# Attention scores on 64 rows of TensorE, causal masks on VectorE and GpSimd, the loop over sequences written out

**Trace summary.** How to read it: one execution, slowest core, us unless ns; L and a number is a source line. 1 busy time by engine, 2 the same in 40 slices (tenths; PEclk the granted TensorE clock), 3 DMA queues, 4 the chain that set the end, 5 groups by cost and what they waited for, 6 DMA issues and landing times.

```text
span 1529.5 us, 24767 instructions
## 1 busy us (share of the span) xinstructions
PE 1221.3 (80%) x8370; PEld 612.5 (40%) x8370; DVE 1005.2 (66%) x2361; ACT 790.5 (52%) x916; POOL 189.4 (12%) x239
## 2 busy tenths in 40 slices
PE   1795689888787897878977887878978789878877
PEld 1333234433443434524444344434335244454544
DVE  1675878786487847786567865877467875754522
ACT  1274275546454683647545574546736476453252
POOL 8103001210030100210012100301002010110000
PEclk8599799989998999989999899989999899978688
DMA  2000000000000000000000000000000000000000
GB/s 67 8 1 8 0 1 1 9 0 1 9 1 8 1 1 9 8 1 1 1 9 8 1 1 9 8 1 1 1 9 1 1 1 1 8 1 1 7 1 7
DMA packets 12652, 8.19 MB, mean 5 GB/s; under 512 B 1129, under 2 KB 12526, under 8 KB 12526
## 3 DMA queue, kind: packets, MB, share of 16 engines
q1 hardware_dynamic: 12526, 6.50, 1.5%
HBM read 4.40 MB, written 2.10 MB: 4 GB/s over the span
## 4 chain that ended last, share of the span: by engine, by line
PE 41%; DVE 23%; issue 19%; ACT 8%; DVEq 6%; POOL 3%; POOLq 0%; DMA 0%; ACTq 0%
DVE neg_max L846 10%; PE score L1076 9%; PE pv L1118 7%; PE wide L1157 7%; DVEq L745 6%; PE wide L1103 5%; PE score L1169 4%; ACT probs L697 3%; PE turn L984 2%; ACT k_t L681 2%; PE wide L1060 1%; DVE x L947 1%; PE score L1079 1%; ACT room L719 1%; DVE bn L760 1%
## 5 line engine op out<-in xcount | busy, mean ns | idle before, releaser
L846 DVE TENSOR_REDUCE neg_max<-score 128x1 f32<-128x512 f32 (+3 forms) x1024 | 562.6, 586 | 239.4 <-PE score L1079 162.8
L697 ACT ACTIVATE probs<-wide 128x1024 f32<-128x1024 f32 (+3 forms) x512 | 430.9, 863 | 372.2 <-PE wide L1103 197.1
L1076 PE MATMUL score<-k_t,q_t 128*128 128x512 bf16 (+3 forms) x1024 | 369.1, 377 | 173.6 <-DVE neg_max L846 119.7
L1076 PEld LDWEIGHTS score<-k_t,q_t 128*128 128x128 bf16 x1024 | 100.8, 100 | 502.0 <-DVE neg_max L846 348.6
L1103 PE MATMUL wide<-q_t,k_t 128*128 128x512 bf16 (+3 forms) x1024 | 283.4, 349 | 15.4 <-ACT probs L697 6.4
L1118 PE MATMUL pv<-probs,v_one 128*32 128x512 f32 (+3 forms) x2048 | 241.8, 545 | 1.0 <-ACT probs L697 0.8
L1103 PEld LDWEIGHTS wide<-q_t,k_t 128*128 128x128 bf16 x1024 | 97.0, 100 | 97.4 <-ACT probs L697 29.1
L687 ACT ACTIVATE q_t<-turn 128x1024 bf16<-128x1024 bf16 x64 | 65.4, 1022 | 95.7 <-PE turn L1090 95.6
L1079 PE MATMUL score<-mask_qk,id_b 128*128 128x128 bf16 x512 | 113.1, 226 | 0.0
L1106 PE MATMUL wide<-mask_kq,id_b 128*128 128x128 bf16 x512 | 105.1, 226 | 0.0
L1157 PE MATMUL wide<-att_t,wt 128*128 128x512 f32 x144 | 76.0, 669 | 12.0 <-ACT k_t L681 6.8
(11 more groups left out here) (156 smaller groups left out, 1408.5 us busy)
## 6 DMA issues: line engine op xcount, KB each, us to landing
x<-in_L_attn_z_dram SPq DMA_DIRECT2D x8, 256.0 KB, 2.9
out_dram<-x SPq DMA_DIRECT2D x8, 256.0 KB, 2.3
room<-in_L_ffn_e_l_dram SPq DMA_DIRECT2D x2, 256.0 KB
room<-in_L_ffn_e_up_dram SPq DMA_DIRECT2D x2, 128.0 KB
room<-in_L_ffn_e_w_dram SPq DMA_DIRECT2D x2, 128.0 KB
room<-in_L_ffn_e_l_dram SPq DMA_DIRECT2D x2, 128.0 KB
room<-in_L_ffn_e_down_dram SPq DMA_DIRECT2D x2, 128.0 KB
room<-in_L_attn_w_qkv_dram SPq DMA_DIRECT2D x1, 192.0 KB
```

Of the source, the lines that this page charges most:

```text
L697: nc.scalar.activation(probs[:, i % RING, 2 * half:2 * half + 2, c0:], wide[buf][:, :, c0:], ACT.Exp).then_inc(wide_free[buf], 1)
L846: nc.vector.tensor_reduce(neg_max[:, layer, qb, h:h + 1], score[buf][:, 0:width], AX.X, ALU.max, negate=True).then_inc(score_free, 1)
L1076: ins = nc.tensor.matmul(score[buf][:, 0:width], q_t[layer][:, h // 2, P * qb:P * (qb + 1)], k_t[layer][:, h % 2, h // 2, 0:width], start= ...
```

**Starting point.**

| what | value |
|---|---|
| time, median of 3 runs | 1522.45 us (1521.93 to 1526.52) |
| the profiled execution: span | 1529.5 us |
| TensorE (PE) busy, matmuls | 1221.3 us (80%), 8370 |
| TensorE weight loads (PEld) busy | 612.5 us (40%) |
| VectorE (DVE) busy | 1005.2 us (66%) |
| ScalarE (ACT) busy | 790.5 us (52%) |
| GpSimd (POOL) busy | 189.4 us (12%) |
| row maxima, all widths, x1024 | 562.6 us |
| exponentials, all widths, x512 | 430.9 us |
| mask matmuls in `score`, x512 | 113.1 us |

**Reference program.**

```python
x = x + attn(layernorm(x))          # 16 heads of 8 features
#   scores = q @ k.T / sqrt(8);  att = softmax(scores);  z + (att @ v) @ w_proj + b_proj
x = x + ffn(layernorm(x))
#   q, k, v = heads of rms(x);  q, k = rms of each head
#   scores = where(causal, q @ k.T / sqrt(8), -inf);  attn = softmax(scores)
#   x = x + (attn @ v) @ wo;  a router picks 2 of 4 experts;  x + sum of w_e * expert_e
```

**Change tried.** Keys are kept once, 128 rows for a pair of heads. Each score matmul, in both tasks, contracts over the 64 rows of its own head, placed on the lower or upper half of the array. The order of the score tiles alternates between the two heads of a pair. The mask matmuls are gone: in attention 2 VectorE adds a mask while it takes the row maximum, with one instruction that also writes the sums to a tile that is not read; and after the exponential GpSimd sets the masked elements of the diagonal block to zero, for four heads in one instruction, and `values` waits for that. ScalarE copies all 128 rows of the keys, VectorE none. The loop over the six middle passes is replaced by six copies of its body, with constant semaphore counts.

```diff
-            (SEQS - 2, first_half(True, True, True) + second_half(True, True, True)),
+            *[(1, first_half(True, True, True) + second_half(True, True, True)) for _ in range(SEQS - 2)],
...
+def tile_of(tile):
+    pair, rest = divmod(tile, 2 * BLOCKS)
+    return 2 * pair + rest % 2, rest // 2
...
-        k_t = [sb(f"k_t{i}", [P, 2, PAIRS, TOKENS], BF16) for i in range(2)]
+        k_t = [sb(f"k_t{i}", [P, PAIRS, TOKENS], BF16) for i in range(2)]
...
+                elif name == "shifted" and args[0] == 1 and args[2] == 1:     # GpSimd
+                    i = args[1]
+                    c0 = P * (i % BLOCKS)
+                    for half in range(2):
+                        first, per = now.fill("wide", ("shifted", 1, i, half))
+                        pool.wait_ge(wide_free[first % 2], now.count(first // 2 + 1, per // 2))
+                    diagonal = probs[:, i % RING, :, c0:c0 + P]
+                    nc.gpsimd.affine_select(out=diagonal, in_=diagonal, compare_op=ALU.is_ge, fill=0.0, base=0,
+                                            pattern=[[0, GROUP], [1, P]], channel_multiplier=-1).then_inc(masked, 1)
...
-                        nc.scalar.activation(flat(k_t[layer][0:ROWS, 0, 4 * half:4 * half + 4, :]),
-                                             flat(wide[buf][0:ROWS, :, :]).bitcast(BF16), ACT.Copy).then_inc(k_even[layer], 1)
+                        nc.scalar.activation(flat(k_t[layer][:, 4 * half:4 * half + 4, :]),
+                                             flat(wide[buf][:, :, :]).bitcast(BF16), ACT.Copy).then_inc(wide_free[buf], 1)
...
-                    else:
-                        ins = nc.vector.tensor_copy(flat(k_t[layer][ROWS:, 1, 4 * half:4 * half + 4, :]),
-                                                    flat(wide[buf][ROWS:, :, :]).bitcast(BF16))
...
-                    nc.vector.tensor_reduce(neg_max[:, layer, qb, h:h + 1], score[buf][:, 0:width], AX.X, ALU.max,
-                                            negate=True).then_inc(score_free, 1)
+                    if layer:
+                        ins = nc.vector.tensor_tensor_reduce(out=unread[:, tile % 4, 0:width], in0=score[buf][:, 0:width],
+                                                             in1=mask_qk[:, TOKENS - width:], scale=-1.0, scalar=F32_MAX,
+                                                             op0=ALU.add, op1=ALU.min, accum_out=neg_max[:, layer, qb, h:h + 1])
+                    else:
+                        ins = nc.vector.tensor_reduce(neg_max[:, layer, qb, h:h + 1], score[buf][:, 0:width], AX.X, ALU.max,
+                                                      negate=True)
+                    ins.then_inc(score_free, 1)
...
-                    ins = nc.tensor.matmul(score[buf][:, 0:width], q_t[layer][:, h // 2, P * qb:P * (qb + 1)],
-                                           k_t[layer][:, h % 2, h // 2, 0:width], start=True, stop=not layer)
-                    if layer:
-                        ins = nc.tensor.matmul(score[buf][:, P * qb:width], id_b[:, :], mask_qk[:, :], start=False, stop=True)
+                    ins = nc.tensor.matmul(score[buf][:, 0:width], q_t[layer][at:at + ROWS, h // 2, P * qb:P * (qb + 1)],
+                                           k_t[layer][at:at + ROWS, h // 2, 0:width], start=True, stop=True,
+                                           tile_position=(at, 0))
...
                     for k in range(2):                                         # task "shifted"
-                        ins = nc.tensor.matmul(wide[buf][:, k, c0:], k_t[layer][:, k, pair, P * kb:P * (kb + 1)],
-                                               q_t[layer][:, pair, c0:], start=True, stop=not layer)
-                        if layer:
-                            ins = nc.tensor.matmul(wide[buf][:, k, c0:c0 + P], id_b[:, :], mask_kq[:, :], start=False, stop=True)
+                        at = ROWS * k
+                        ins = nc.tensor.matmul(wide[buf][:, k, c0:], k_t[layer][at:at + ROWS, pair, P * kb:P * (kb + 1)],
+                                               q_t[layer][at:at + ROWS, pair, c0:], start=True, stop=True,
+                                               tile_position=(at, 0))
...
-                    written(now, ("shifted", layer, i, 0), ("shifted", layer, i, 1))
+                    if layer:
+                        done, each = now.fill("mask", ("shifted", 1, i, 1))
+                        pe.wait_ge(masked, now.count(done + 1, each))
+                    else:
+                        written(now, ("shifted", layer, i, 0), ("shifted", layer, i, 1))
```

More of the change, by code:

```diff
@@ L133 @@
 NWT = 31
-SETUP_FILLS = {"wide": (NWT + 7) // 8, "score": 2, "turn": 1, "pv": 0, "step": 0}
+SETUP_FILLS = {"wide": (NWT + 7) // 8, "score": 2, "turn": 1, "pv": 0, "step": 0, "mask": 0}
 FILLS = {
@@ L142, with fills_of @@
     "step": ("shifted",),
+    "mask": ("shifted",),
 }
+def fills_of(name, order):
+    found = [n for n, task in enumerate(order) if task[0] in FILLS[name]]
+    return [n for n in found if order[n][1] == 1 and order[n][3] == 1] if name == "mask" else found
 def chosen(plan, wanted):
@@ L246, in __init__ @@
         self.base, self.per, self.index = dict(before), {}, {}
-        for name, kinds in FILLS.items():
-            fills = [n for n, task in enumerate(order) if task[0] in kinds]
+        for name in FILLS:
+            fills = fills_of(name, order)
             self.index[name] = {n: i for i, n in enumerate(fills)}
@@ L251, in __init__ @@
         self.done = {}
-        assert times == 1 or all(self.per[n] % 2 == 0 for n in ("wide", "score"))
     def after(self):
@@ L263, in place @@
         first += (self.earlier.times - 1) * per
-        if self.times > 1:
-            own = self.base[name] - self.per[name] + self.index[name][self.order.index(task)]
-            assert own == first, (name, task, own, first)
         return first, self.per[name]
@@ L296, with __init__ @@
 class Now:
-    def __init__(self, slot, j=None):
-        self.slot, self.j, self.n = slot, j, 0
+    def __init__(self, slot):
+        self.slot, self.n = slot, 0
     def count(self, value, per):
-        return value if self.j is None else self.j * per + value
+        return value
     def seq(self, per=1, c=0):
@@ L309, in first_seq @@
     def first_seq(self):
-        return self.j is None and self.slot.done.get(self.slot.order[self.n], 0) == 0
+        return self.slot.done.get(self.slot.order[self.n], 0) == 0
     def fill(self, name, task=None):
@@ L319, in walk @@
     for slot in SLOTS:
[L320 to L323, removed]
-        else:
[L325 to L328, removed]
+        now = Now(slot)
+        for now.n, task in enumerate(slot.order):
+            part(now, *task)
 def program(nc, t, out):
@@ L346, in program @@
         spare = room[:, NWT * P + 3 * D:]
-        mask_f = spare[:, 0:2 * P].rearrange("p (a n) -> p a n", a=2)
         gate_raw = spare[0:EXPERTS, 2 * P:3 * P]
@@ L363, in program @@
         id_b = sb("id_b", [P, P], BF16)
-        mask_qk = sb("mask_qk", [P, P], BF16)
-        mask_kq = sb("mask_kq", [P, P], BF16)
+        mask_qk = sb("mask_qk", [P, TOKENS])
+        unread = sb("unread", [P, 4, TOKENS], BF16)
         before = sb("before", [P, EXPERTS, EXPERTS])
@@ L438, in program @@
         pool_step = sem("pool_step")
+        masked = sem("masked")
         stats_ready = [sem(f"stats_ready{i}") for i in range(5)]
@@ L452, in program @@
         ktok_ready = [sem(f"ktok_ready{i}") for i in range(2)]
-        k_even = [sem(f"k_even{i}") for i in range(2)]
         max_ready = [sem(f"max_ready{i}") for i in range(2)]
@@ L542, in _ @@
             nc.gpsimd.memset(id_f[:, :], 0.0)
-            nc.gpsimd.memset(mask_f[:, :, :], 0.0)
+            nc.gpsimd.memset(mask_qk[:, :], 0.0)
             nc.gpsimd.memset(before[:, :, :], 1.0)
@@ L550, in _ @@
                                     base=0, pattern=[[-1, P]], channel_multiplier=1)
-            nc.gpsimd.affine_select(out=mask_f[:, 0, :], in_=mask_f[:, 0, :], compare_op=ALU.is_ge, fill=MASKED,
+            nc.gpsimd.affine_select(out=mask_qk[:, TOKENS - P:], in_=mask_qk[:, TOKENS - P:], compare_op=ALU.is_ge, fill=MASKED,
                                     base=0, pattern=[[-1, P]], channel_multiplier=1)
-            nc.gpsimd.affine_select(out=mask_f[:, 1, :], in_=mask_f[:, 1, :], compare_op=ALU.is_ge, fill=MASKED,
-                                    base=0, pattern=[[1, P]], channel_multiplier=-1)
             nc.gpsimd.affine_select(out=before[:, :, :], in_=before[:, :, :], compare_op=ALU.is_gt, fill=0.0,
@@ L560, in _ @@
                                          base=0, pattern=[[-1, EXPERTS], [1, EXPERTS]], channel_multiplier=0))
-            nc.gpsimd.tensor_copy(id_b[:, :], id_f[:, :])
-            nc.gpsimd.tensor_copy(mask_qk[:, :], mask_f[:, 0, :])
-            nc.gpsimd.tensor_copy(mask_kq[:, :], mask_f[:, 1, :]).then_inc(consts, 1)
```

(31 more changed lines are left out.)

**Estimate beforehand.** No engine was taken as full: a fixed order of work bounds the kernel, TensorE and VectorE alternating on the chain. Gains of 28, 35, 38, 10 and 12 us sum to 123; 1522 less 123 is about 1400 us, range 1330 to 1475.

**Outcome.** Change in run time: +3.4%.

The changed kernel takes 1573.29 us (median of 4 runs, 1567.97 to 1584.39) against 1523.16 us before (4 runs): ratio 1.0336, 95% interval 1.0292 to 1.038. It is slower by 50 us, where 123 us less had been forecast.

A forecast was written before the change was run, and what follows sets the result against it.

The forecast's parts named there:

- the slow start behind a loop's end: TensorE's first matmuls after the 4.13 us standstill at a pass's end: about half speed for some microseconds; 5.5 us a turn together.
- The strongest way to the other side: Attention 2: masked maximum at half the plain rate adds about 200 us to VectorE, ending near 1560 us; any slowdown over 0.3%: 0.11.
- the pairs: Two matmuls of a half step, on separate row halves and banks, may run side by side: 38 us, half of 76.
- the single scores: Score matmuls that wait for VectorE between tiles: only 10 us counted for them from separate row halves.
- The loop's end: End of each middle pass: five turns written out, 5.5 us each, give back about 28 us.
- The masks and the key copies: 1024 TensorE mask matmuls removed, half of 72 us on the chain: 35 us; VectorE's key copies, a third of 39.1: 12 us.
- GpSimd's selection: 128 selections of 512 columns on GpSimd, 0.6 us each, perhaps twice that; should stay off the chain.

**Why the prediction was wrong.**

**The main cause.** Score matmuls that use one half of the array at a time did not hold TensorE's clock. With only the number of rows put back from 64 to 128, all else as in the changed kernel (each score then sums both heads of a pair), the granted clock went from 0.823 to 0.913 and the time from 1573.3 to 1511.0 us. At the two levels of 1.0 and 0.5 that is 554 against 263 us at half speed. The single matmuls for the row maxima do most of it: with only the pairs for the exponentials on 64 rows, side by side, the kernel took 1516.8 us at 0.897, 313 us of it at half speed; with only the single ones on 64 rows 1592.5 us at 0.858, 453 us at half speed, though no pair overlapped and no column was missing. Switches between 64-row tiles and the full array do not explain the clock: with only the pairs on 64 rows the order of weight loads has 847, with only the single matmuls 936, and in the changed kernel, with the lowest clock of the three, 459. It is the rows used and not the numbers in them: with the other head's rows padded by zeros and the masks on TensorE, 128 rows had 0.925.

The 62 us are not the clock alone. A matmul on all 128 rows behind one on 64 rows starts about 0.1 us later than behind one on 128 (0.31 against 0.21 us for 512 columns at the full clock), which by an estimate from 459 such switches is up to 46 us of TensorE's time; the overlap of the pairs gives some back. No run parts the three.

**The step that failed** was to price TensorE's work at the speed that it ran at before. The prediction took matmuls and waits away and let the rest keep its durations. The clock stood in it only as the slow start behind a loop's end (5.5 us a turn less 4.13 us of standstill); that the 64-row matmuls could lower it for everything else was put at nothing. The strongest way to the other side that it named, a masked maximum at half the plain rate and 1560 us, came near the measured time for a wrong reason: the masked maximum took 687 ns against 686 for the plain one. Between the forecast and the measured time lie 173 us: 110 are the 64-row matmuls (48 us of gain expected, 38 for the pairs and 10 for the single scores, and 62 us of loss measured), 36 the masks and key copies, 27 the loop.

**The loop's end: 28 us expected, 1.3 us measured.** With the passes written out, the tile order changed, and everything else as before, the kernel took 1521.6 against 1522.8 us (interval: 7 us less to no change). The forecast took 5.5 us for each of five turns, and at the turns it was right: from the last values step before a turn to the second behind it, the five took 68.3 us with the loop and 36.9 us without, 6.3 us a turn. The gain was lost elsewhere. ScalarE's 25 table loads in front of exponentials, 1283 ns each, waited 2.8 us in all with the loop: they ran straight behind ScalarE's work before. Written out they waited 34.7 us for the pairs' scores, and the exponentials came after both. On the chain of waits they went from under 1% to 2% of the span, and 25 of them are 32 us at most. Whether the written-out passes or the new tile order moved them was not tried.

**The masks and the key copies: 35 and 12 us expected, 11 us measured.** The forecast put half of the masks' 72 us on TensorE and a third of VectorE's 39.1 us of key copies on the chain. At 128 rows, with masks and padded key copies taken away, the time moved from 1521.6 to 1511.0 us. VectorE did get its time back, 1007.4 to 976.7 us busy: the 83 ns read of the accumulator behind each masked maximum, which the prediction did not count, runs inside the maximum's record. But the time at half speed rose from 228 to 263 us, and the values matmuls stood still for 9.9 us for GpSimd's selection. How much of the missing 36 us each of these took was not tried.

**The pairs: 38 us expected, nothing came.** The forecast let the two matmuls of a pair run side by side and took half of their 76 us on the chain. The mechanism was right: at the full clock two matmuls of 512 columns took 0.39 us in place of 0.59. But with the pairs alone on 64 rows the kernel took 1516.8 us, and 1511.0 us with all on 128. The pairs' line fell from 5% to 3% of the chain; against that, the time at the lower clock rose from 263 to (1 - 0.897) / 0.5 x 1517.3 = 313 us, and 847 switches between tile shapes came in. Where the single scores were on 64 rows already, putting the pairs there too did bring 19 us (1592.5 to 1573.3 us). The Trainium skill ("TensorEngine Tiling (Array Packing)", Performance Considerations, PSUM Bottleneck) warns that tiling speeds up TensorE but not the reading of its results; this case agrees: ScalarE's exponentials, which read the pairs' scores, were busy for 428.9 us with the pairs on 128 rows and 429.0 us with them on 64.

**GpSimd's selection was judged rightly in size**: 0.6 us expected, 651 ns measured. It was not wholly off the chain, as had been expected: 20 times a values matmul stood still for it, 10.0 us in all. Still, the kernel with it and 128-row matmuls was faster than the one with the masks on TensorE.

So the ledger is, from 1522.8: passes written out and tile order -1.3; masks and key copies -10.6; pairs on 64 rows +5.8; single scores on 64 rows +56.5; end 1573.3 us. The last two depend on their order: with the single scores first they are +81.5 and -19.3.

**What to carry to other kernels.**

Before a matmul is put on fewer rows, ask what holds TensorE's clock: a score matmul of 512 columns took 0.38 to 0.39 us at the full clock on 64 rows and on 128 alike, and here 128 rows kept the array at 2.4 GHz for longer and the kernel 62 us shorter. Use row tiles where both halves work at the same time, where matmuls of one shape follow each other, and where TensorE's end is what others wait for; here even the pairs side by side brought nothing by themselves (1516.8 against 1511.0 us). After any change to TensorE's work, read the mean granted clock first, and time an untouched matmul in both traces: if that got longer (here 618 to 684 ns), the edit has cost clock, and part of its price stands in lines that were not edited. After a loop is written out, see where ScalarE's table loads stand.

**What the runs showed that was not expected.**

- A TensorE whose matmul records cover every microsecond can stay at half speed: 16 us at 0.50 with 64-row matmuls and 128-row adds by turns. The records hide waits, so starts have to be compared: 0.76 us for 512 and 128 columns there, 0.54 us in the kernel before at the same clock.
- Switches between 64-row and 128-row matmuls are dear: 1024 adds of 128 columns between 64-row score matmuls made the kernel 295 us slower (1573.3 to 1868.0 us), and the mean clock fell to 0.73. By an estimate from the starts a switch costs 0.11 us at half speed, and the adds bring 1653 switches more (2112 against 459), which is some 180 us if all of them end on the path. No run parts that from the clock and from the adds' own time.
- The masked maximum with an accumulated output is two instructions on VectorE, 687 ns for 512 columns and 83 ns to read the accumulator, but the second runs inside the first: one such maximum starts 0.61 us after another, a plain one 0.60 us.
- Why matmuls on half the rows hold the clock less well stays open; the runs show that they do, not how the chip counts them.
